# One-hots of the four slots by four VectorE operations with the key as scalar operand

### What does this kernel compute?

```
def _rgcn_layer(x, edge_index, edge_type, W, root, bias):
    h = jnp.einsum('nd,rdf->rnf', x, W)
    msg = h[edge_type, src]
    agg = jax.ops.segment_sum(msg, dst, num_segments=x.shape[0])
    return agg + x @ root + bias
...
h = jnp.maximum(_layernorm(x, axis=-1), 0.0)
x = x + _L0_gnn_ref(h, edge_index, edge_attr_2, ...)
h = jnp.maximum(_layernorm(x, axis=-1), 0.0)
x = x + _L1_gnn_ref(edge_index, h, edge_type_8, ...)
```

### What does the change do?

The comparison of a line of 0 to 319 (plus one) with the four slot keys was one operation with both operands broadcast, the line in PSUM as fp32. It becomes four, one for each slot, with the line as fp16 in SBUF and the key as an fp32 scalar operand by partition, which is copied out of `slots_raw` once. The spill one-hots stay as they were.

```diff
+        slot_key = sb("slot_key", [P, ROUTED, SLOTS])
+        line_h = sb("line_h", [P, REL_W], FP16)
...
-                step(eng.tensor_scalar(slots_raw[:, :, :], slots_raw[:, :, :], routed[:, 0:1], None, MUL))
+                step(eng.tensor_scalar(slot_key[:, :, :], slot_keys, routed[:, 0:1], None, MUL))
+                step(eng.tensor_scalar(line_h[:, :], line_c[:, :], 1.0, None, ADD))
...
-                            eng.tensor_tensor(TB[0:BLOCKS, par, :, :],
-                                              line[0:BLOCKS, :].unsqueeze(1).to_broadcast([BLOCKS, SLOTS, REL_W]),
-                                              slot_keys[0:BLOCKS, bass.ds(at, 1), :].rearrange("p a s -> p (a s)")
-                                              .unsqueeze(2).to_broadcast([BLOCKS, SLOTS, REL_W]), ALU.is_equal)
+                            for slot in range(SLOTS):
+                                eng.tensor_scalar(TB[0:BLOCKS, par, slot, :], line_h[0:BLOCKS, :],
+                                                  slot_key[0:BLOCKS, bass.ds(at, 1), slot:slot + 1]
+                                                  .rearrange("p a s -> p (a s)"), None, ALU.is_equal)
```

### What did one profiled run look like?

The page is one execution under the profiler, slowest core; times in us unless marked ns, Lnnn a source line. Parts: engine busy times, 40 slices in busy tenths (PEclk is TensorE's granted clock), DMA queues, the critical chain, the costliest instruction groups (busy, mean ns, idle before and its releaser), DMA issues.

```text
span 7152.5 us, 165621 instructions
## 1 busy us (share of the span) xinstructions
PE 6243.8 (87%) x44686; PEld 3790.7 (53%) x44686; DVE 4668.2 (65%) x8820; ACT 3298.3 (46%) x9852; POOL 4482.5 (63%) x4738
## 2 busy tenths in 40 slices
PE   5888888888888888888888856999999859999998
PEld 3555555555555444444444433666665535666655
DVE  6777776776776444444444453888888827888887
ACT  4555555555553222222222235666663355666643
POOL 5766676776675777777777750555556514555565
PEclk8777777777777666666666655999999959999999
DMA  3111111111112111111111134555553254555533
GB/s 105 26 24 24 24 24 24 25 24 24 24 24 57 26 26 26 26 26 26 26 26 26 26 104 134 143 142 142 142 141 75 76 158 125 141 142 142 142 86 81
DMA packets 451058, 502.48 MB, mean 70 GB/s; under 512 B 119416, under 2 KB 370296, under 8 KB 450488
## 3 DMA queue, kind: packets, MB, share of 16 engines
q0 software_dynamic: 150912, 154.84, 12.9%
q1 hardware_dynamic: 212280, 231.30, 11.5%
q10 hardware_dynamic: 87808, 115.66, 4.9%
HBM read 366.17 MB, written 139.11 MB: 71 GB/s over the span
## 4 chain that ended last, share of the span: by engine, by line
PE 57%; POOL 19%; issue 12%; DVE 5%; DVEq 3%; ACT 2%; ACTq 1%; DMA 0%; POOLq 0%; SPq 0%; PEldq 0%
POOL rows L450 19%; PE ZY L809 16%; PE A L801 10%; PE A L1022 7%; PE A L1003 6%; PE F L819 5%; PE A L1007 4%; PE ZY L867 2%; PE G L867 2%; DVEq L1261 2%; PE C L831 2%; PE C L833 2%; ACT wide L584 1%; PE G L848 1%; ACTq L590 1%
## 5 line engine op out<-in xcount | busy, mean ns | idle before, releaser
L450 POOL DMA_INDIRECT rows<-table,index x3168 | 2990.9, 944 | 1118.5 <-issue 946.8
L461 POOL DMA_INDIRECT rows_p<-table,index_p x1536 | 1448.6, 943 | 1347.7 <-ACT index_p L735 1072.0
L801 PE MATMUL A<-T,rows 128*64 128x360 f32 (+1 forms) x6336 | 1800.3, 679 | 318.1 <-DMA rows<-table,index 284.0
L1451 DVE TENSOR_TENSOR T<-C,slots_raw 98x1280 bf16<-98x1280 f32 x768 | 1145.7, 1492 | 354.9 <-PE A L1022 352.4
L1251 DVE TENSOR_TENSOR T<-N,coef 128x1440 f32<-128x1440 f32 (+1 forms) x784 | 1296.1, 1653 | 82.3 <-DVE coef L1244 0.5
L539 ACT ACTIVATE A_sb<-A 128x360 f32<-128x360 f32 (+1 forms) x1568 | 707.2, 451 | 1343.5 <-PE A L801 1126.6
L1240 DVE TENSOR_TENSOR N<-N,rel 128x160 f32<-128x160 f32 (+1 forms) x784 | 260.4, 332 | 1402.5 <-PE A L801 1395.4
L809 PEld LDWEIGHTS ZY<-wide,A_sb 128*104 128x104 f32 x7056 | 986.9, 236 | 340.8 <-issue 273.2
L809 PE MATMUL ZY<-wide,A_sb 128*104 128x64 f32 x7056 | 1051.4, 326 | 0.8 <-ACT A_sb L539 0.6
L545 ACT ACTIVATE Z_sb<-ZY 104x64 f32<-104x64 f32 x784 | 175.7, 224 | 1582.9 <-PE ZY L809 1582.9
L801 PEld LDWEIGHTS A<-T,rows 128*64 128x64 f32 x6336 | 457.2, 179 | 834.7 <-issue 399.1
(11 more groups left out here) (166 smaller groups left out, 6303.7 us busy)
## 6 DMA issues: line engine op xcount, KB each, us to landing
y<-wide ACTq DMA_DIRECT2D x784, 144.0 KB
wide<-y SPq DMA_DIRECT2D x768, 147.0 KB
wide<-loc SPq DMA_DIRECT2D x784, 96.0 KB
rows<-table,index POOLq DMA_INDIRECT x3168, 2.4
rows_p<-table,index_p POOLq DMA_INDIRECT x1536
table<-H SPq DMA_DIRECT2D x16, 640.0 KB, 3.9
H<-x SPq DMA_DIRECT2D x2, 3136.0 KB, 11.2
table<-x SPq DMA_DIRECT2D x4, 960.0 KB, 10.1
```

The lines of the kernel that those rows point to most:

```text
L450: eng.indirect_dma_start(rows[:, place, t, :], None, table[l], bass.IndirectOffsetOnAxis(ap=index[:, place, t:t + 1], axis=0),).then_inc(s ...
L461: eng.indirect_dma_start(rows_p[:, place, t, :], None, table[l], bass.IndirectOffsetOnAxis(ap=index_p[:, place, t:t + 1], axis=0),).then_i ...
L801: return eng.matmul(A[par][half * D:(half + 1) * D, 0:LAYER_K[l] * WINDOW], rows_t, T[:, par, t, 0:LAYER_K[l] * WINDOW], start=(t < 2), st ...
L1451: eng.tensor_tensor(TB[0:BLOCKS, par, :, :], line[0:BLOCKS, :].unsqueeze(1).to_broadcast([BLOCKS, SLOTS, REL_W]), slot_keys[0:BLOCKS, bass ...
```

### How fast was the old version?

| | us |
|---|---|
| median of 3 runs | 7162.17 (7150.02 to 7170.09) |
| the profiled execution: its time, its span | 7154.26, 7152.5 |
| PE busy (TensorE's matmuls) | 6243.8, 87% |
| DVE busy (VectorE) | 4668.2, 65% |
| POOL busy (GpSimd) | 4482.5, 63% |
| ACT busy (ScalarE) | 3298.3, 46% |

### What did the forecast say?

TensorE was taken to bound the feed groups, its wait for T the groups without. About 0.3 us in each of 104 pairs, 31 us, off the earlier 7162.17 us median gave the forecast of 7132 us, range 7110 to 7162.

### What happened to the run time?

Run time went down by 0.54%.

| | before | after |
|---|---|---|
| median, us | 7153.15 (7150.02 to 7170.09, 5 runs) | 7112.76 (7111.8 to 7133.78, 5 runs) |
| ratio | | 0.9946, 95% interval 0.9928 to 0.9965 |
| span of the profiled execution, us | 7152.5 | 7110.1 |

The kernel became faster by 40 us, 0.56% by the medians and 0.54% by the ratio. (The median of before is lower than the 7162.17 us of the first three runs because two more runs were added.)

What follows compares the result with a forecast made beforehand.

Steps and rivals of the forecast that it cites:

- a shorter one-hot brings nothing where there is a feed: Routed groups with a feed: TensorE is busy for the whole 300 us, VectorE for 245, so no gain there.
- T is late once in a pair, in 104 pairs: Last 104 groups of each layer, without feed: TensorE waits for VectorE's T once per pair, 52 pairs a layer.
- The size of the wait: Groups without a feed: about 0.3 us on the path in each of 104 pairs, 31 us in all.
- the ceiling of 33 us: TensorE's whole idle share without a feed, 2.7 us in 50 over twice 308 us, as the most to be gained.
- The idle time in brackets: Groups without a feed: TensorE idles 0.32 us before it can read T, once in a pair of groups.
- The new operation: One-hot of 320 elements on VectorE: 280 to 295 ns each, 1.11 to 1.18 us for four, 0.31 to 0.38 less.
- PSUM and 32-bit data were what made the old operation slow: Old one-hot on VectorE: it reads PSUM and 32-bit data, which the change removes; 1492 ns for 1280 elements.
- The keys' preparation: Done once in layer 1: expected to change by a microsecond or two.
- The way to the other side: Four operations issue-bound or without fast form, 430 ns each: 24 us more wait, 7186 us; slower by over 0.3%: chance 0.08.

### Why was the prediction right, and where it was off?

The main cause of the 40 us: in the last 104 routed groups of each relational layer, which have no feed, TensorE waited once in each pair of groups for VectorE to finish T, and with the shorter one-hots it no longer waits. These stretches fell from 305.8 to 286.8 us in each layer, 38 of the 42 us between the two profiled spans. With the new form in these groups alone the kernel took 7119.5 us (ratio 0.9947, the whole change 0.9946); with the new form only in the other 280 groups it took 7156.0 us beside 7156.6 us before.

Point by point:

- That a shorter one-hot brings nothing where there is a feed: right. VectorE does 48 us less in 300 there, and TensorE the same 2584 matmuls; the stretches changed by 1.1 and 1.3 us of 909. The last 260 groups with a feed took 845.85 us before and 845.69 after. But the ground given, TensorE busy for 300 us of 300, is no proof. With the line read from PSUM the row showed 300.00 us too, while 2568 matmuls ran in it and the same 260 groups took 851.8 us. Ends of matmuls are modelled, and here they covered the wait; the count of matmuls and the time of a fixed number of groups showed it.
- That T is late once in a pair, in 104 pairs: right, and the step that carries the forecast.
- The size of the wait, 0.3 us, and the ceiling of 33 us: this term was mis-sized. It measured 0.37 us, the 19.05 us by which each stretch shrank over 52 pairs, 38 us in all. The idle time in brackets (0.32 us) runs from a modelled end that reaches about 0.07 us beyond the moment at which the next matmul could start: after the change the spill matmuls are recorded from 5463.62 for 0.71 us, and the next ones start at 5464.26. From start to start the gap shows whole: 1.02 us before, 0.64 us after. The 42 us between the two spans are these 38, 2.4 in the stretches with a feed, and 1.9 ahead of the routed groups, which is within the scatter of the traces; 31 were forecast.
- The forecast of 7132 us and its range, 7110 to 7162: the measured 7112.8 us are 19 us below the forecast and 3 us inside the range. Of the 19 us, 9 are the median of before, which was 7162.2 us with three runs and 7153.2 with five, and 10 are the larger gain, 7 of them the mis-sized wait (38 us instead of 31). By the sum's own ceiling the time could not fall below 7129 us; the range reached 19 us further without a reason given, and that the result lies in it owes something to luck.
- The new operation, 280 to 295 ns, and 0.31 to 0.38 us less for four: a single record was nearly that (304 ns), but each starts before the record of the one in front ends, and four take 0.94 us at best and up to 1.09 us. T came 0.47 us earlier. VectorE's saving was 404 us, not 260. This cost the forecast little, because TensorE takes up only 0.37 us: with half of the operations left out in these groups the time was 7114.1 us, and the stretch 286.4 us.
- That PSUM and 32-bit data were what made the old operation slow: wrong as it was put. One operation of the old form, with line and keys 16-bit in SBUF, takes 1493 ns (1492 before), and the kernel 7159.1 us. The form is needed as well as the source: four operations with the scalar key take 1.93 us from PSUM in 32 bits (kernel 7219.8 us), 1.27 us at best from SBUF in 32 bits (7148.7 us) and 0.94 us at best from SBUF in 16 bits (7112.8 us). That the scalar key does it, and not the cut into four, was not run by itself; but the spill operation, of the old form and with 640 elements, took 815 ns, so that four of 320 elements would be no shorter than one of 1280 (an estimate, 1.06 ns an element and 137 ns fixed, from 815 and 1492 ns). The table of tiers in the Trainium skill, VectorE: DVE Perf Modes (The perf-mode tier table), has tensor_scalar at 4x for bf16 in SBUF, at 2x for fp32 in SBUF and at no more than 2x from PSUM; the trace agrees in the order, with 16-bit data at the top. The same page of the Trainium skill (What auto-detection actually checks) wants every tensor to be 16-bit with a step of one for the faster mode of an operation with two; the keys, each repeated over a line, have no such step, and the 1493 ns beside 1492 agree.
- The keys' preparation, a microsecond or two: it cost 0.2 us. The multiplication that makes the new keys took 998 ns, as the old one did, and the operation that makes the 16-bit line delayed the next one by 0.23 us. That the routed groups began 1.9 us sooner is not its doing: where the preparation began, the trace of after already stood 3.2 us ahead.
- The way to the other side, 7186 us for an operation with no fast form: it was real for another source. With the line left in PSUM the four operations took 1.93 us and the kernel 7219.8 us, more than the sum gave: the two stretches without a feed grew by 43 us, and the last 260 groups with a feed by 9 us over both layers, since then VectorE binds there too. The four operations of the change follow each other without a gap, about 0.21 us from start to start; whether the addresses from a register have a part in that was not separated.

### What carries over to other kernels?

An engine that is busy for 83% of a stretch may hold up the others once in every period: look for the place where its result comes last, and count how many periods have it. Nine tenths of VectorE's saving were hidden here, and the rest came from 27% of the groups. Measure such a gap from start to start of the matmuls, and compare the count of matmuls or the time of a fixed number of groups, since modelled ends can hide a short wait. For one-hots on VectorE, the key as a scalar operand and a line of 16 bits in SBUF were needed together: with the old form, or with the line in 32 bits in SBUF, the kernel was no faster than before, within its interval, and with the line in 32 bits in PSUM it was slower. A 16-bit line in PSUM was not run.

### What did the runs show of the hardware?

- A one-hot of 1280 elements by one operation with both operands broadcast takes 1492 ns from PSUM in 32 bits and 1493 ns from SBUF in 16 bits.
- GpSimd's gathers slow down with what VectorE reads, though neither waits for the other. In the stretch from 4800 to 5300 us their mean was 943 ns with the old operation (its sources in PSUM and SBUF) and the same from 4470 to 5640 us with four operations from PSUM, 975 ns with four 16-bit operations from SBUF, 974 ns with four 32-bit ones, and 1318 ns where one operation read two tensors from SBUF. Even there the stretches without a feed took 305.9 and 306.0 us against 305.8 before, so the slower gathers cost no time that can be seen. The Trainium skill, GPSIMD Engine Reference (1. Specifications), says that GpSimd shares its SBUF interfaces with VectorE and meets contention in VectorE's 2-port modes and with two SBUF inputs; the trace goes with both, by the 975 and the 1318 ns.
- It may go both ways: four 16-bit operations took 0.94 or 0.95 us in 26 of 30 groups with a feed (4800 to 4900 us), but 0.97 to 1.09 us in 22 of 35 without (5400 to 5500 us), and in 19 of these 22 they started 0.14 to 0.36 us after a gather did; four 32-bit ones took 1.27 us, and up to 1.49 us. That the gather is the cause was not tested alone, and three times the 32-bit ones took 1.27 us though they started 0.14 to 0.18 us after a gather.
- A stretch in which TensorE does the same work can start at either level of the clock. In the 20 us from 4460 us of the span the granted clock was 1.00 after the change, 0.97 before it, and 0.51 and 0.50 in the traces with the line in PSUM and with one operation from SBUF; 174, 170, 93 and 90 matmuls ran in them. The other four traces stood at 0.83 to 1.00 there. What set the level was not looked into.
